# Paced weight loads, filler products and moved row work in an eight-core LSTM and mixture-of-experts kernel

**Profiler page.** The page is one execution under the profiler, slowest core; times in us unless marked ns, Lnnn a source line. Parts: engine busy times, 40 slices in busy tenths (PEclk is TensorE's granted clock), DMA queues, the critical chain, the costliest instruction groups (busy, mean ns, idle before and its releaser), DMA issues.

```text
span 1088.0 us, 60323 instructions; the slowest of 8 cores (1080.4 to 1088.0 us)
## 1 busy us (share of the span) xinstructions
PE 978.8 (90%) x23229; PEld 864.5 (79%) x23229; DVE 847.2 (78%) x7918; ACT 628.9 (58%) x3370; POOL 169.7 (16%) x266
## 2 busy tenths in 40 slices
PE   6798998999998999889999999999998989997676
PEld 1477887888888888779899898888888988876664
DVE  1788888888888888888777778898866778886355
ACT  1454776777677787756566554434655654444640
POOL 1000233222133332251111110000111110000000
PEclk9555555555555555569999999999999999998996
DMA  8502365556366665324445445411044444456900
GB/s 266 184 7 63 106 176 152 160 165 183 103 187 187 187 187 168 119 82 120 139 131 152 127 135 149 137 49 52 23 132 126 140 117 141 135 151 196 275 2 4
DMA packets 108558, 144.42 MB, mean 133 GB/s; under 512 B 9282, under 2 KB 74466, under 8 KB 108269
## 3 DMA queue, kind: packets, MB, share of 16 engines
q1 hardware_dynamic: 107789, 139.64, 43.5%
q0 software_dynamic: 480, 0.92, 0.3%
HBM read 114.58 MB, written 25.43 MB: 129 GB/s over the span
## 4 chain that ended last, share of the span: by engine, by line
PE 65%; issue 12%; DVE 12%; ACT 8%; DMA 1%; PEldq 0%; DVEq 0%; PEld 0%; POOL 0%; SPq 0%; POOLq 0%; ACTq 0%
PE LGA L1794 12%; PE LGB L1794 7%; PE LGB L1804 7%; PE LGA L1804 7%; PE DP L1891 6%; PE LGO L1794 5%; PE AP L1754 5%; PE LGO L1804 4%; DVE H L1229 4%; DVE LGO L1215 4%; PE AP L1891 3%; ACT TOG L964 3%; ACT TC L967 3%; PE DP L1723 2%; PE LGA L1844 1%
## 5 line engine op out<-in xcount | busy, mean ns | idle before, releaser
L962 ACT ACTIVATE TG<-LGA 128x3 f32<-128x3 f32 x512 | 88.4, 173 | 332.5 <-DVE LGA L1215 329.2
L1794 PE MATMUL LGA<-H,WL 128*128 128x16 f16 (+1 forms) x3072 | 203.6, 174 | 29.7 <-DVE H L1229 6.7
L1229 DVE SCALAR_TENSOR_TENSOR H<-TOG,TC 128x1 f16<-128x1 f32 x1024 | 154.6, 159 | 71.6 <-ACT TC L967 16.7
L1794 PEld LDWEIGHTS LGA<-H,WL 128*128 128x128 f16 x3072 | 154.7, 100 | 63.6 <-DVE H L1229 46.3
L1794 PE MATMUL LGB<-H,WL 128*128 128x16 f16 (+1 forms) x3072 | 197.6, 172 | 0.2 <-issue 0.2
L1804 PE MATMUL LGB<-H,WH 128*128 128x2 f16 (+1 forms) x3072 | 189.8, 170 | 0.7 <-issue 0.7
L967 ACT ACTIVATE TC<-DC 128x1 f32<-128x1 f32 x1024 | 165.9, 201 | 3.6 <-DVE WORK L1220 1.0
L1804 PE MATMUL LGA<-H,WH 128*128 128x2 f16 (+1 forms) x3072 | 164.0, 170 | 1.3 <-issue 1.0
L851 POOL TENSOR_TENSOR EW<-GL,EW 128x240 f16<-128x240 f32 x144 | 103.8, 721 | 360.6 <-DVE H L1235 360.6
L1794 PEld LDWEIGHTS LGB<-H,WL 128*128 128x128 f16 x3072 | 156.3, 100 | 0.3 <-issue 0.3
L1804 PEld LDWEIGHTS LGB<-H,WH 128*128 128x128 f16 x3072 | 154.6, 99 | 0.8 <-issue 0.8
(11 more groups left out here) (330 smaller groups left out, 2812.4 us busy)
## 6 DMA issues: line engine op xcount, KB each, us to landing
EW<-split_weights SPq DMA_DIRECT2D x244, 256.0 KB, 4.0
EW<-in_stream SPq DMA_DIRECT2D x96, 256.0 KB, 4.1
split_weights<-EW SPq DMA_DIRECT2D x96, 256.0 KB, 3.9
EW<-in_factors SPq DMA_DIRECT2D x32, 256.0 KB, 5.1
EW<-in_factors SPq DMA_DIRECT2D x8, 512.0 KB, 13.0
EW<-in_resident SPq DMA_DIRECT2D x7, 512.0 KB, 13.4
XP<-split_weights SPq DMA_DIRECT2D x8, 256.0 KB, 7.2
EW<-in_tmpw SPq DMA_DIRECT2D x6, 256.0 KB, 8.4
```

The lines of the kernel that those rows point to most:

```text
L1229: V.scalar_tensor_tensor(h16[:, c, 0:1], TOG[:, c:c + 1], 1.0, TC[:, c:c + 1], ALU.add, ALU.mult).then_inc(l_hi[c], 1)
L1794: ins = PE.matmul(dst, wh(WL, c, at + k), src, start=False, stop=False)
```

**Timings so far.**

| what | value |
|---|---|
| median of 3 runs | 1086.44 us (1086.26 to 1090.74) |
| the profiled execution: its own time, its span | 1089.84 us, 1088.0 us |
| spans of the 8 cores | 1080.4 to 1088.0 us |
| PE, DVE, ACT, POOL busy | 978.8, 847.2, 628.9, 169.7 us |
| share of the chain that ended last: PE, issue, DVE, ACT, DMA | 65%, 12%, 12%, 8%, 1% |

**Task.**

```python
x = x + L0_ffn(L0_cond(x, cond))      # low-rank layer per batch, top-2 of 8 experts, 256 -> 64 -> 256
x = x + L1_ffn(L1_cond(x, cond))
x = x + L2_ffn(L2_cond(x, cond))      # tanh layer, softmax over the 2 best of 8 experts, 256 -> 256
x = x + L3_ffn(L3_cond(x, cond))      # low-rank layer, 8 gated experts and a shared one, layer norm

def L1_cond(x, h0, Wx, Wh, b):
    x_proj = x @ Wx + b
    def step(carry, xp_t):
        prev_h, prev_c = carry
        h_bar = xp_t + prev_h @ Wh
        i, f, o = sigmoid(h_bar[:, 0:H]), sigmoid(h_bar[:, H:2*H]), sigmoid(h_bar[:, 2*H:3*H])
        next_c = f * prev_c + i * tanh(h_bar[:, 3*H:4*H])
        return (o * tanh(next_c), next_c), o * tanh(next_c)
    return scan over the 512 steps

def L1_ffn(u, ...):                    # E_S = 2 shared and E_R = 8 routed experts, 256 -> 1024 -> 256
    h_s = experts_mlp(u, g_shared, W1_s, b1_s, W2_s, b2_s).sum(axis=-2)
    scores = sigmoid(u @ centroids)
    gpk, i_topk = top_k(scores, 2)
    h_r = (gpk / scores.sum(-1) * chosen outputs of experts_mlp(u, g_routed, ...)).sum(-2)
    return u + h_s + h_r
```

**Modification.** Three things. The load order of block 2 is changed behind set 8's first half, and each quarter of the last seven half sets also waits until TensorE has finished a given first product of an expert: product UP + n * UP / BEHIND for the n-th quarter, with UP = 4 products to an expert, so three quarters to an expert. TensorE gets filler products (`warm`) ahead of named stages of tile 0 and of block 2; they write a bank that nothing reads there, with the columns given in `WARM`. And GpSimd's `row_half` and `row_add` of blocks 1 and 2 move from the end of the opening to the first six slots of block 0.

```diff
--- before.py
+++ after.py
@@ -365,11 +365,12 @@
 
 LOAD_ORDER = [[(e, half) for e in range(SPLIT_NB if q == 0 else 0, NEW) for half in range(2)] for q in range(NQ - 1)]
 LOAD_ORDER.append([(e, half) for e in (0, 1, 2, 3, 6, 4, 5, 7) for half in range(2)] +
-                  [(8, 0), (9, 0), (8, 1), (10, 0), (9, 1), (11, 0), (10, 1), (11, 1)])
+                  [(8, 0), (9, 0), (8, 1), (9, 1), (10, 0), (10, 1), (11, 0), (11, 1)])
 
 
 QUARTERS = 4
 AFLOAT = 2
+BEHIND = 3
 
 
 def step_of(q, stage, i):
@@ -412,6 +413,12 @@
 
     left = max(0, min(FILL - half, FILL_TIME - half - full)) // 32 * 32
     return [min(384, left - at) for at in range(0, left, 384)]
+
+
+WARM = {("tile", 0): {"y0T": 2048, "log0": 3072, "h0T": 2560, "x1T": 2048, "xp": 2048}}
+WARM["chunk", NQ - 1] = {
+        "uT": 2048, "xnT": 3072, "up": 1536, "sum1T": 1792, "z2": 1024, "log2": 3072, "x3T": 1536, "mid": 1792, "y3T": 2560,
+        "log3": 1792, "nT": 11264, "outs": 2816}
 
 
 class Slots:
@@ -732,7 +739,7 @@
                 sp.wait_ge(split_out[i], 16 * 2 * UPS * (NEW // SPLIT_NB))
             sp.wait_ge(own_row, NQ)
 
-            in_flight = []
+            in_flight, last = [], []
 
             def half_set(q, e, half):
 
@@ -746,6 +753,10 @@
                     in_flight.append((ready, load_count(q, e, half) - 16 * ((QUARTERS - 1 - k) // AFLOAT)))
                     if begin is not None and begin + k < T:
                         sp.wait_ge(l_pre[2], begin + k + 1)
+                    if (q, e) >= (NQ - 1, NB + 2) and (e, half) != (NB + 2, 0):
+                        u = min(UP + len(last) * UP // BEHIND, NE1 * UP - 1)
+                        sp.wait_ge(a_fill, a_at(("chunk", q), "up", u) + 1)
+                        last.append((e, half, k))
                     if at in (RESIDENT_PLACE, RECURRENT_PLACE):
                         v, w, o = k // 2, HW // 2, k % 2 * (HW // 2)
                         dst, src = set_half(half, at)[v][:, o:o + w], split[e, half, :, v * HW + o:v * HW + o + w]
@@ -828,7 +839,7 @@
 
             def row_half(q, half):
                 n = OWN[q]
-                g.wait_ge(both_in, 16 * sum(len(parts_of_rows(p)) for p in range(q + 1)))
+                g.wait_ge(both_in, 16 * sum(len(parts_of_rows(p)) for p in range(NQ if q else 1)))
                 dst = (RXO, RW)[half][q][0:n, :]
                 G.tensor_scalar(dst, dst, col("half", 1, 1 - half)[0:n, :], None, ALU.mult).then_inc(own_sum, 1)
 
@@ -836,13 +847,6 @@
                 n = OWN[q]
                 g.wait_ge(own_sum, 2 * q + 2)
                 G.tensor_tensor(RW[q][0:n, :], RW[q][0:n, :], RXO[q][0:n, :], ALU.add).then_inc(own_row, 1)
-
-            def own_rows(q):
-                for k in range(len(parts_of_rows(q))):
-                    row_part(q, k)
-                for half in range(2):
-                    row_half(q, half)
-                row_add(q)
 
             def set_low(n, u, k):
                 g.wait_ge(e_gain, SET_PIECES.index((n, u, k)) + 1)
@@ -870,7 +874,8 @@
             for kind, k in behind:
                 set_low(*SET_PIECES[k])
             for q in range(1, NQ):
-                own_rows(q)
+                for k in range(len(parts_of_rows(q))):
+                    row_part(q, k)
 
             def power(q, number, dst, src):
                 g.wait_ge(p_in, 2 * q + number)
@@ -893,6 +898,12 @@
             for q in range(NQ):
                 n = OWN[q]
                 for k, items in enumerate(PLAN["chunk", q]):
+                    if q == 0 and k < 3 * (NQ - 1):
+                        g.wait_ge(l_lo[1], WINDOWS[q][1] + k + 2)
+                        if k % 3 < 2:
+                            row_half(1 + k // 3, k % 3)
+                        else:
+                            row_add(1 + k // 3)
                     for stage, i, j, parts, _ in items:
                         if stage == "eps1":
                             power(q, 1, SM[0:n, 5:6], SM[0:n, 4:5])
@@ -1875,10 +1886,20 @@
                     ins = PE.transpose(bank[0:w, i * n:(i + 1) * n], src[0:n, 0:w], IDF[0:n, 0:n])
                 ins.then_inc(d_fill, 1)
 
+            def warm(columns):
+
+                for at in range(0, columns, C * D):
+                    w = min(C * D, columns - at)
+                    PE.matmul(LGA[:, 0:w], IDH[:, :], DWH[:, 0:w], start=True, stop=True)
+
             def run(part, slot, stages, entries=None):
                 for items in PLAN[part] if entries is None else [PLAN[part][j] for j in entries]:
                     slot()
                     for stage, i, j, parts, _ in items:
+                        if i == j == 0 and stage in WARM.get(part, ()):
+                            if part[0] == "chunk":
+                                pe.wait_ge(l_gate[0], T)
+                            warm(WARM[part][stage])
                         if stage in stages:
                             stages[stage](i, j, j == parts - 1)
                     if part[0] == "chunk" and part[1] < NQ - 1:
```

**Effect.** New time over old: 0.9955, so close to no change.

| | before | changed |
|---|---|---|
| median of 11 runs | 1088.05 us (1085.36 to 1092.04) | 1083.24 us (1080.54 to 1088.29) |
| ratio, 95% interval | | 0.9955 (0.9939 to 0.9970) |
| the profiled execution: its own time, slowest span | 1089.84, 1088.0 us | 1085.97, 1084.1 us |

The page of the changed kernel, slowest core (core 3): busy tenths in 40 slices, and the chain that ended last.

The account below looks back on a forecast made before the run. The last block, alone for 96 us after the recurrence, was taken as a serial chain of TensorE products and VectorE and ScalarE evacuations, where the change acts. 1086.4 - 4 - 5 - 1 = 1076.4, say 1076.5 us, range 1069 to 1084.

Parts of the forecast that it names:

- The stalls: Tail behind the last step: loads fill the DMA engines and hold up TensorE; pacing seven half sets gains 4 us.
- The clock: Tail behind the last step: TensorE runs at a low clock; filler products in idle stretches gain 5 us net.
- the last 24 products: Products behind the norm's transposes at the end: 5.34 us, which a full clock would halve, 2.7 us.
- two windows: 1000 to 1004 and 1048 to 1052 us, clock 0.62 and 0.65: near full clock some 1.3 us each.
- The fillers' own cost: Tail: added products, 34,304 columns, 14.3 us at 2.4 GHz, fill idle stretches and cost a part back.
- strongest rival: Stalls not from loads; fillers at low clock overrun their waits in opening and tail; near 1090 us; slower given 0.06.
- The opening: Before the recurrence: 11,776 more columns, 4.9 us at 2.4 GHz, pay for themselves if they raise the clock; 0.
- The row work on GpSimd: GpSimd rows moved from the opening into block 0: at most 1 us gained.

**Why the prediction was wrong.**

Forecast were 1076.5 us and a gain of 10 us; measured were 1083.24 us and a gain of 0.45% (0.30 to 0.61), 4.9 us. The main cause of the gain is that the last seven half sets of weights (1 MB each) are issued behind TensorE's products and no longer fill the DMA engines: with that pacing and its load order alone the kernel took 1084.9 us beside 1088.96 us of before, ratio 0.9957 (0.9939 to 0.9974), which is as much as the whole change (0.9955). All else in it comes to nothing that these intervals show. What failed is the forecast for the clock, 5 us where 1.0 us was measured.

- **The stalls, 4 us forecast: right.** The reading was that TensorE, idle with "issue" as the cause while the DMA engines were full, had its instructions or its weights come late behind loads wanted later. With pacing alone the experts of the last block (the tokens of steps 386 to 511, which run behind the last step) took 41.4 us instead of 47.3 and the kernel gained 4.7 us. With the same seven half sets cut to a sixteenth of their bytes, so that most of those weights are missing, TensorE's idle time by "issue" fell from 7.8 to 0.07 us (means of the cores) and the experts took 36.6 us. Of the two candidates it was the instructions: on three cores TensorE runs 255 to 257 instructions from one such wait to the next, 23 of the 25 longer waits of all cores end 2.2 to 2.6 us behind the start of a 16 KB transfer on the instruction queue, and none is at an instruction that waits for a semaphore, as weights wanted now would have it. The new load order alone left the experts at 46.1 us and the kernel at a ratio of 0.9992 (0.9979 to 1.0006). A part of the gain is not idle time: 2.5 of the 5.9 us are faster products, with the experts at a granted clock of 0.93 instead of 0.88 and no filler in the kernel. The Trainium skill, "Runtime: NRT & Kernel Launch", section "Instruction fetch mechanics", says that an engine fetches its program in 16 KiB blocks through a DMA queue of its own and that the cost of it is mostly hidden. The trace agrees on the size (4 transfers, 0.07 MB in 1000 to 1032 us); hidden it was only with the small loads (0.07 us idle), and not at a DMA share near 1 (7.8 us).
- **The clock, 5 us forecast: this step failed.** The prediction took the stretches at half clock as lost time, counted 2.7 us for the last 24 products and 1.3 us for each of two windows, and set next to nothing against that for the fillers, whose time it worked out as 14.3 us. The filler products of the last block did what they were meant to do: with them alone the last stretch of the kernel ran at a granted clock of 1.00 instead of 0.70. But that kernel took 1088.02 us, ratio 0.9991 (0.9978 to 1.0004), 1.0 us with zero inside the interval; the time behind the last step fell by 1.7 us. The last stretch got only 0.7 us shorter (11.0 to 10.2 us), since behind the products VectorE adds the eight experts' outputs one each 0.61 us, 4.9 us in all; the half clock had TensorE at 5.3 us there, hardly more. The prediction halved TensorE's time on the chain and didn't look at what stood right behind it.
- **The fillers' own cost: mis-sized.** They were to fill waits. Ahead of the norm TensorE waited 4.9 us, and the filler there, 22 products, took 4.92 us on cores at full clock but 5.8 to 7.0 us on the six of eight cores of one profile where the granted clock was below 1.00 in it. This is the overrun that the prediction named as its strongest rival. The stretch from the last layer's experts to the norm grew from 14.9 to 17.3 us there; in two other kernels with the same filler (the block's fillers alone, and the changed kernel without those of the opening), where only three cores of eight had the long one, it was 15.7 and 15.9 us. Without that filler it was 15.4 us, and the stretch behind it 12.3 instead of 10.3 us. Its stretch and the next together took 25.9 to 27.6 us with the filler, 27.7 without it but with the others, and 25.9 in the kernel before, so against that kernel it gained nothing.
- **The opening, 0 us forecast: wrong side.** The fillers of the first tile took the first step of the recurrence from 51.9 to 53.6 us; without them it was at 51.8 us. They did raise the clock there (on one core 0.66 instead of 0.50 from 40 to 80 us), and they take 6.9 us on that core (1.42, 2.17, 1.24, 1.03, 1.03). That core's first step was not late at all, others' were, by up to 3.1 us, in one profile of each kernel. The whole time doesn't show the loss: without these fillers it was 1083.57 us, ratio 0.9964 (0.9938 to 0.9990) to the kernel before.
- **The row work on GpSimd, at most 1 us forecast: nothing seen.** The 512 steps took 934.0 us before and after. The move was not run by itself.

The sum of the pieces is 4.7 for pacing, 1.0 for the block's fillers, less 1.7 for the opening's: 4.0 us, beside 4.9 measured, within its interval (3.3 to 6.6). The measured 1083.24 us lies inside the range, 1069 to 1084, near its upper end; but the forecast gain was 9.9 us, and the medians moved by 4.8. (The base of the forecast, 1086.44 us, was the median of three runs; eleven gave 1088.05.) Without the clock step the same sum would have given a gain of 5 us. That this is so near the measured one is luck in part: the pieces were 4.7 us instead of 4 for the stalls, a loss of 1.7 instead of 0 in the opening, and nothing seen instead of 1 on GpSimd.

The Trainium skill, "TensorE: Matmul & The Clock Gate", section "What's actually happening", has the array's clock follow how busy TensorE has been of late, at one of two levels. The profile agrees on the two levels for most cores: on core 7 of the kernel before 0.50 (1.2 GHz) while TensorE idled ahead of the norm, and in the changed kernel 1.00 (2.4 GHz) from 1064.5 us on, in the later part of the filler. Two cores of the changed kernel's profile, 2 and 3, show a third value, 0.81 in each 8 us from 1032 to 1056 us, with TensorE busy for 7.0 to 8.0 us of them; there the measurement decides, and what held those cores at 0.81 stays open.

**What to carry to other kernels.**

Where a core streams weights at full DMA rate while TensorE runs a long stream of short products, look for idle time with "issue" as its cause and for transfers of the instruction queue just ahead of it: spreading the loads over the time until they are needed was worth more here than having them early. Measure the floor by loading slivers of the same transfers before tuning the pace: here it was 36.6 us beside 47.3, and the pace chosen got to 41.4, so there is more to be had. Before paying for a clock with filler work, read on the chain what stands right behind the slow products, since here a clock that was put right gained only down to VectorE, 0.7 us of the 2.7 counted.

**What the runs showed that was not expected.**

- The instructions' share of the traffic is tiny (0.8% of the DMA engines' time in 1000 to 1030 us of core 7) and yet their delay cost TensorE 7.8 us of 98, 0.8 to 4.1 us for each wait on cores 0 and 7. TensorE ran 255 to 257 instructions between two of them.
- At equal traffic the order of the loads made no difference that the time shows: ratio 0.9992 (0.9979 to 1.0006).
- The granted clock can fall inside the work that fillers were to guard: on core 7 of the changed kernel it was 1.00 up to 1054.5 us and 0.50 from 1056.5 to 1062.5 us, behind products that waited for VectorE between them, and the filler placed next began at half clock.
